# One eight-core graph-network kernel: GpSimd adds the exponentials of the first attention layer, sums are inverted where they stand, and the step tables are set anew

## The chip, the cores and the metric

The kernel runs on the eight cores of one Trainium2 chip. Each core takes two of the sixteen graphs and there is no traffic between cores. The metric is the device time in microseconds (us) of the slowest core. Each core has TensorE (PE in the profile; its weight loads are PEld), VectorE (DVE), ScalarE (ACT), GpSimd (POOL) and SyncE (SP, which here only issues DMAs). Every engine works through its own program in order, and waits on semaphores.

## The reference

Four graph layers follow each other, each on a normalised and rectified copy of `x`, each added to `x`. The change is in the first; its loops are shared by the others only in two small places.

```python
for layer in (L0, L1, L2, L3):
    h = maximum(layernorm(x), 0)          # x: (16, 512, 256)
    x = x + layer(h, adj)

def L0(h, adj):                           # 8 heads of 32
    q, k, v = heads(h @ Wq), heads(h @ Wk), heads(h @ Wv)
    scores = where(adj, q @ k.T / sqrt(32), -inf)
    out = softmax(scores) @ v
    return relu(out) @ Wo

def L1(x, adj):                           # three rounds
    for l in range(3):
        scores = leaky_relu(si[:, None] + sj[None, :] + attn_b[l])   # si, sj: rows of x @ attn_w
        h = layernorm(x + softmax(where(adj_or_eye, scores, -inf)) @ x)
        x = layernorm(h + gelu(h @ W1[l] + b1[l]) @ W2[l] + b2[l])
    return x
# L2: bilinear scores, softmax, product, elu.  L3: rank-1 scores as in L1, softmax, product, elu.
```

## The kernel before

A core's two graphs are called streams 0 and 1. The program of every engine falls into two parts: `heads`, which does the first layer of both streams, and `later`, which does all other layers, one thread for each stream.

**heads** is a loop over steps `i` from -24 to 73. Step `i` from 0 to 63 makes one tile of transposed scores: four groups `k` (0 and 1 of stream 0, 2 and 3 of stream 1) of sixteen tiles, four heads `q` times four tiles `j` of 128 columns. For a tile PE makes the scores and adds the mask in one of two banks `U` (L788, L790) and ACT writes the exponentials to one of eight slots of `PT` (L1205). Row maxima come earlier, from products at L775 that DVE reduces (L1438), four at a time at the steps in `QUADS_AT`. After four tiles `weigh` (L852) multiplies them by the values into bank `Y0` and, with a matrix of ones, sums them into bank `Y1`: four products each, one for each head, on 32 rows of the bank each, so the sums stand repeated 32 times. After the last `weigh` of a group ACT copies both banks to SBUF (L1256, L1257), PE turns the sums (`turn_sums`, L824), DVE inverts 16 columns of them (L1475), ACT spreads the inverses (L1261), PE turns them back (`spread_inverse`, L835), DVE multiplies (L1483), and ACT and DVE write the halves `hT_hi` and `hT_lo` that the output product reads. Tables of step numbers (`QUADS_AT`, `TOP_AT`, `QK_1_AT`, `STAT_1_AT`, `QUERY_AT`, `SPREAD_AFTER` and so on) say at which step each other piece of work stands.

From step 40 on, the string `ORDER` weaves the three threads on all engines alike: each digit lets stream 0, stream 1 or `heads` (digit 2) take its next step. In a layer of L1 a stream takes six steps of rank-1 scores (`r1`: two dot products on DVE, the spread of one of them on PE at L974, DVE's masked maxima at L1559, ACT's leaky rectifier and exponentials at L1288 and L1296), twelve steps `tail` (PE turns four tiles at L1012, ACT and DVE split them into halves at L1306 and L1584, PE weighs the rows, DVE adds them, L1594), a norm, a turn, and 22 steps `forward` (eight chunks: the up product, Gelu on ACT at L1328, the low half on DVE at L1636, the down product). Every engine follows the same string, so a step that is late on one engine holds back what stands behind it there, of whichever stream.

GpSimd has little to do: the low halves of the weights (`split`, L676), the reciprocal roots of the norms (L410), two diagonals (L403), the low half of a stream's `x` in each L1 layer (L717), and DMAs that cast weights (L669).

## Time and profile before

| what | us |
|---|---|
| median of three runs | 485.15 |
| lowest and highest | 484.24 and 487.56 |
| the profiled execution's own time | 483.02 |
| its span on core 7, the slowest | 481.3 |
| spans of the eight cores | 475.2 to 481.3 |

All times of instructions below are of core 7 in the one profiled execution, in us from the start of its span. It was 2.13 us faster than the median of the three runs. The page gives PE as busy for 394.5 us, 82% of the span, DVE 65%, ACT 53% and GpSimd 17%. Matmuls are pipelined, so a PE that is shown busy may still have room; how far apart its instructions begin says more than how long each is shown.

### The profile page before, as it was taken

The numbers are of one execution on the slowest core, as the hardware profiler recorded it, in microseconds if no ns is written. First come the engines' busy times: TensorE is split into PE (matmuls) and PEld (weight loads), VectorE is DVE, ScalarE is ACT, GpSimd is POOL, SyncE is SP. The second block draws the span as 40 slices with busy tenths as digits, with TensorE's granted clock in tenths as the row PEclk, the third lists the DMA queues.
The fourth block names the chain that finished last, engine by engine and source line by source line (L and its number), as shares of the span: only waits on it lengthen the run. The fifth ranks groups of instructions, "written<-read, shape, count | busy, mean of one in ns | idle before, by whom it ended". The sixth has DMA issues, their size and how long they took to land.

```text
span 481.3 us, 7556 instructions; the slowest of 8 cores (475.2 to 481.3 us)
## 1 busy us (share of the span) xinstructions
PE 394.5 (82%) x2666; PEld 250.0 (52%) x2666; DVE 312.5 (65%) x920; ACT 254.9 (53%) x464; POOL 79.6 (17%) x93
## 2 busy tenths in 40 slices
PE   6868987887987649988857997976899898799785
PEld 6433232225233546755646674655666564667464
DVE  5895744711663876467588648569835748888667
ACT  3333445442477265363657554575755354666685
POOL 4120603010401034041022500101110100110100
PEclk9886999988999958999969999998999999999699
DMA  7358797651010033120000200000000000000002
GB/s 201 125 155 189 231 172 148 77 105 25 25 64 1 1 40 108 30 88 1 0 1 7 39 1 1 1 1 0 2 1 1 1 0 2 0 1 1 1 1 87
DMA packets 22660, 23.33 MB, mean 48 GB/s; under 512 B 7120, under 2 KB 18528, under 8 KB 22368
## 3 DMA queue, kind: packets, MB, share of 16 engines
q1 hardware_dynamic: 18288, 19.57, 15.3%
q0 software_dynamic: 4208, 3.28, 5.2%
q8 instruction: 21, 0.34, 0.3%
q14 instruction: 15, 0.12, 0.1%
q10 hardware_dynamic: 128, 0.02, 0.0%
HBM read 22.96 MB, written 3.15 MB: 54 GB/s over the span
## 4 chain that ended last, share of the span: by engine, by line
PE 59%; DVE 19%; ACT 12%; issue 7%; DMA 1%; POOL 1%; ACTq 0%; SPq 0%; POOLq 0%; DVEq 0%
PE Y L852 6%; PE U L423 5%; PE U L425 5%; PE U L424 5%; PE Y L423 4%; PE Y L425 4%; PE Y L424 4%; PE G L423 3%; PE G L424 3%; PE G L425 3%; PE U L788 3%; PE U L790 2%; ACT probs L1296 2%; DVE arena L1656 2%; DVE arena L1584 2%
## 5 line engine op out<-in xcount | busy, mean ns | idle before, releaser
L1636 DVE TENSOR_TENSOR arena<-U,arena 128x512 f16<-128x512 f32 x48 | 33.2, 691 | 63.2 <-ACT U L1328 63.0
L1328 ACT ACTIVATE arena<-U,b_col 128x512 f16<-128x512 f32 x48 | 33.0, 687 | 64.2 <-PE Y L425 54.5
L1205 ACT ACTIVATE arena<-U 128x512 f32<-128x512 f32 x64 | 36.5, 597 | 52.2 <-PE U L790 51.6
L410 POOL TENSOR_TENSOR rstd<-ve,minus_half 128x4 f32<-128x4 f32 x20 | 20.2, 1012 | 244.5 <-DVE mean_neg L540 244.5
L423 PE MATMUL Y<-weights_hi,arena 128*128 128x256 f16 x192 | 52.3, 272 | 1.7 <-ACT arena L1328 1.7
L425 PE MATMUL Y<-weights_hi,arena 128*128 128x256 f16 x192 | 52.3, 273 | 0.0
L424 PE MATMUL Y<-weights_lo,arena 128*128 128x256 f16 x192 | 52.3, 273 | 0.0
L423 PE MATMUL U<-hT_hi,weights_hi 128*128 128x512 f16 x112 | 43.2, 386 | 7.1 <-DVE arena L1636 3.7
L423 PE MATMUL G<-arena 128*128 128x256 f16 x160 | 44.5, 278 | 2.3 <-DVE arena L1594 1.8
L424 PE MATMUL G<-arena 128*128 128x256 f16 x160 | 44.5, 278 | 0.0
L425 PE MATMUL G<-arena 128*128 128x256 f16 x160 | 44.5, 278 | 0.0
L424 PE MATMUL U<-hT_lo,weights_hi 128*128 128x512 f16 x112 | 43.2, 386 | 0.0
L425 PE MATMUL U<-hT_hi,weights_lo 128*128 128x512 f16 x112 | 43.2, 385 | 0.0
L1012 PE MATMUL P<-ident,probs 128*128 128x128 f32 x160 | 25.7, 293 | 17.2 <-DVE arena L1584 14.5
L1584 DVE TENSOR_TENSOR arena<-P,arena 128x512 f16<-128x512 f32 x40 | 27.3, 684 | 8.1 <-ACT arena L1306 7.7
L1328 ACT ACTIVATE U<-U,b_col 128x512 f32<-128x512 f32 x48 | 31.4, 653 | 0.0
L1012 PEld LDWEIGHTS P<-ident,probs 128*128 128x128 f32 x160 | 19.8, 151 | 21.6 <-issue 16.5
L1306 ACT ACTIVATE arena<-P 128x512 f16<-128x512 f32 x40 | 22.6, 587 | 9.9 <-PE P L1012 9.8
L676 POOL TENSOR_TENSOR weights_lo<-arena,weights_hi 128x512 f16<-128x512 f32 x20 | 23.1, 1179 | 26.6 <-DMA arena<-in_L_gnn_W 15.5
L790 PE MATMUL U<-probs,ident_bf 128*128 128x512 bf16 x64 | 24.8, 388 | 0.0
L423 PEld LDWEIGHTS Y<-weights_hi,arena 128*128 128x128 f16 x192 | 18.8, 98 | 7.5 <-ACT arena L1328 2.2
L1296 ACT ACTIVATE probs<-probs,less_top 128x512 f32<-128x512 f32 x32 | 22.6, 712 | 0.0
(261 smaller groups left out, 915.4 us busy)
## 6 DMA issues: line engine op xcount, KB each, us to landing
arena<-in_L_gnn_W SPq DMA_DIRECT2D x5, 1024.0 KB, 6.3
weights_hi<-in_L_gnn_W POOLq DMA_DIRECT2D x6, 512.0 KB, 7.2
qk_parts<-arena SPq DMA_DIRECT2D x8, 256.0 KB, 3.5
arena<-qk_parts SPq DMA_DIRECT2D x12, 128.0 KB, 2.9
x<-in_x SPq DMA_DIRECT2D x2, 512.0 KB, 8.1
z<-in_adj SPq DMA_DIRECT2D x1, 1024.0 KB, 10.5
probs<-in_adj SPq DMA_DIRECT2D x1, 1024.0 KB, 7.1
mask_self<-in_L_gnn_W SPq DMA_DIRECT2D x1, 1024.0 KB, 10.1
```

The source lines that it names most:

```text
L423: nc.tensor.matmul(dst, ah, bh, start=start, stop=False, skip_group_check=True)
L424: nc.tensor.matmul(dst, ah, bl, start=False, stop=False, skip_group_check=True)
L425: return nc.tensor.matmul(dst, al, bh, start=False, stop=stop, skip_group_check=True)
L676: nc.gpsimd.tensor_tensor(lo, src, hi, ALU.subtract).then_inc(w_lo, 1)
L790: nc.tensor.matmul(bank[:, :], ident_bf[:, :], MASK_T[s][:, j, :], start=False, stop=True, skip_group_check=True).then_inc(sT_ps, 1)
L852: last = nc.tensor.matmul(bank[DK * q:DK * q + DK, :], w, PT[:, (HG * n + q) % (2 * HG), :], start=(j == 0), stop=(j == NT - 1))
L1012: last = nc.tensor.transpose(PB[t % 2][:, j * P:j * P + P], PR[:, s, t, j * P:j * P + P], ident[:, :])
L1205: nc.scalar.activation(PT[:, i % (2 * HG), :], U[i % 2][:, :], ACT.Exp, scale=SCALE)\
L1296: nc.scalar.activation(PR[:, s, t, :], PR[:, s, t, :], ACT.Exp, bias=less_top[:, s, t:t + 1], accum_out=RSUM[:, s, 0, t:t + 1]).then_inc(p ...
L1328: nc.scalar.activation(dst, U[c % 2][:, :], ACT.Gelu, bias=b1_col[:, l, c:c + 1]).then_inc(g_ready[s], 1)
L1584: v.tensor_tensor(PTL[:, i, :], PB[i % 2][:, :], PTH[:, i, :], ALU.subtract)\
L1636: v.tensor_tensor(GL[:, c % 2, :], U[c % 2][:, :], GH[:, c % 2, :], ALU.subtract)\
```

## The change

In groups 1, 2 and 3 (`ADDED`) the ones-products of `weigh` are gone. GpSimd adds the exponentials instead: one 128 by 512 addition for each tile with `j` of 1 to 3, twelve for a group, 36 in all, into four sums `ACC` (one for each head) that lie in the weight blocks of the second L1 layer. `gather` then multiplies the four sums by the ones, once for each head, into `Y1`. Group 0 keeps its ones-products. In all four groups the sums stay in `Y1`, DVE inverts them there in four pieces of 128 columns at the steps in `INVERT_AFTER`, and the product with the values is made there too; `turn_sums`, `spread_inverse` and ACT's copies for them are gone. ACT now also waits for the additions before it overwrites a slot of `PT`.

Since `ACC` needs the room, the cast of that layer's up weights moves to step 73 and its splits into stream 0's first `forward`; the next two sets of splits move on as well. The step tables and `ORDER` are new. Outside the first layer, GpSimd's low half of `x` now waits until DVE has finished the small operations of the same `r1`, and the reciprocals of the row sums are made four at a time in one instruction (10 in place of 40).

```diff
-QUADS_AT = (0, 4, 8, 11, 14, 17, 20, 23, 26, 29)
+QUADS_AT = (0, 5, 7, 11, 14, 15, 19, 21, 24, 28)
...
-TOP_AT = (-6, 9, 21, 33)
-SPREAD_AFTER = (TAKE_AFTER + 4, TAKE_AFTER + 3, TAKE_AFTER + 4, TAKE_AFTER + 3)
+VALUES_AFTER = 6
+TAKE_AFTER = 19
+TOP_AT = (-6, 9, 19, 33)
+GATHER_AFTER = 19
+INVERT_AFTER = ((1, 2, 3, 5), (1, 1, 3, 4), (2, 4, 5, 5), (3, 3, 3, 4))
+SPREAD_AFTER = tuple(TAKE_AFTER + steps[-1] for steps in INVERT_AFTER)
+ADDS = HG * (NT - 1)
+ADDED = (1, 2, 3)
...
-STAT_1_AT = -8
-NORM_1_AT = -6
+STAT_1_AT = -16
+NORM_1_AT = -7
...
-QUERY_AT = FIRST_WOVEN - 2
+QUERY_AT = 32
...
-ORDER = ("22222222220022022022220220222022022022000200020022210011010111010011110001101110",
...
+ORDER = ("22222202222022002020220022000222000000202022002222222220100101111100100011101011",
...
+        ACC = [W[:, W_UP + 1, 2 * N * i:2 * N * i + 2 * N].bitcast(F32) for W in (WH, WL) for i in range(2)]
...
+                def add_tile(b):
...
+                    k, _, _, q, j = col_tile(b)
+                    if j:
+                        n = added_by(b)
+                        pool.wait_ge(exp_done, b + 1)
+                        if j == 1 and n > HG:
+                            pool.wait_ge(sums_ps, ADDED.index(k))
+                        if n > HG:
+                            pool.wait_ge(added, n - HG)
+                        sofar = PT[:, (b - HG) % (2 * HG), :] if j == 1 else ACC[q]
+                        nc.gpsimd.tensor_tensor(ACC[q], sofar, PT[:, b % (2 * HG), :], ALU.add).then_inc(added, 1)
...
                 def rank1(s, use):
                     yield from idle(4)
+                    pool.wait_ge(small_done[s], SMALL * use + SMALL)
                     lower_x(s, use)
...
-                        for blk, at in ((W_DOWN + 1, (0, 0, 6)), (W_UP + 2, (0, 0, 16)), (W_DOWN + 2, (0, 1, 8))):
+                        for blk, at in ((W_UP + 1, (0, 0, 1)), (W_DOWN + 1, (0, 0, 12)), (W_UP + 2, (1, 0, 2)),
+                                        (W_DOWN + 2, (0, 1, 8))):
...
+                    def gather(k):
...
                         s, g = divmod(k, 2)
+                        pe.wait_ge(added, added_by(TILES * (k + 1) - 1))
+                        free.wait("Y1")
+                        for q in range(HG):
+                            last = nc.tensor.matmul(YB[1][DK * q:DK * q + DK, :], ones[:, 0:DK], ACC[q], start=True, stop=True)
+                        last.then_inc(sums_ps, 1)
+                        free.by("Y1", (o_lo[s], g + 1))
...
-                        for bank, name in ((YB[0], "Y0"), (YB[1], "Y1")):
+                        for bank, name in ((YB[0], "Y0"), (YB[1], "Y1"))[:1 if k in ADDED else 2]:
...
+                            if i >= 2 * HG and group_of(i - 2 * HG)[0] in ADDED:
+                                act.wait_ge(added, added_by(i - 2 * HG))
...
+                        for k in range(GROUPS):
+                            for c in range(NT):
+                                if i == TILES * k + TAKE_AFTER + INVERT_AFTER[k][c]:
+                                    dve.wait_ge(*sums_of(k))
+                                    cols = YB[1][:, c * P:c * P + P]
+                                    v.reciprocal(cols, cols).then_inc(sum_inv, 1)
...
-                            dve.wait_ge(p_ready[s], NT * use + i + 1)
-                            v.reciprocal(RINV[:, s, 0, i:i + 1], RSUM[:, s, 0, i:i + 1]).then_inc(rinv_ready[s], 1)
+                        if i == 1:
+                            dve.wait_ge(p_ready[s], NT * (use + 1))
+                            v.reciprocal(RINV[:, s, 0, :], RSUM[:, s, 0, :]).then_inc(rinv_ready[s], 1)
```

Line numbers below are those of each kernel's own file; those of the changed one are higher by 13 to 33. Before the change, PE's program at the end of the second group (steps 34 to 36) reads as follows; `Y0` is the bank of the values' products, `Y1` that of the sums, and `SUMS` lies in `weights_lo`.

```order
L824 MATMUL P0<-ident,weights_lo 128x128 x4
L788 MATMUL U0<-weights_hi,weights_lo 128x512
L790 MATMUL U0<-probs,ident_bf 128x512
L788 MATMUL U1<-weights_hi,weights_lo 128x512
L790 MATMUL U1<-probs,ident_bf 128x512
L852 MATMUL Y0<-arena,weights_hi 32x512 x4
L852 MATMUL Y1<-arena,ones 32x512 x4
L835 MATMUL P1<-ident,weights_lo 128x128 x4
```

In the changed kernel PE's program around the same place (steps 35 to 38) has the gather of the four sums, whose inputs in `weights_hi` and `weights_lo` are `ACC`, and no turns.

```order
L821 MATMUL U1<-weights_hi,weights_lo 128x512
L823 MATMUL U1<-probs,ident_bf 128x512
L857 MATMUL Y1<-weights_hi,ones 32x512 x2
L857 MATMUL Y1<-weights_lo,ones 32x512 x2
L821 MATMUL U0<-weights_hi,weights_lo 128x512
L823 MATMUL U0<-probs,ident_bf 128x512
```

Two turns and the ones-products of each `weigh` left this stretch; one gather came in, and it stands between two scores.

At the end of `heads` PE's program before the change has the last `weigh`, and then stream 0's turned tiles (L1012) between the two turns of the sums; stream 0's four row products follow, and stand around stream 1's output product.

```order
L852 MATMUL Y0<-arena,weights_hi 32x512 x4
L852 MATMUL Y1<-arena,ones 32x512 x4
L1012 MATMUL P0<-ident,probs 128x128 x4
L824 MATMUL U0<-ident,weights_lo 128x128 x4
L1012 MATMUL P1<-ident,probs 128x128 x4
L835 MATMUL U1<-ident,weights_lo 128x128 x4
```

In the changed kernel stream 0's tail has ended by then (its last rows, L436 to L438, stand ahead of the last `weigh`); the gather is followed directly by stream 1's output product (`hT_hi1`).

```order
L436 MATMUL G1<-arena 128x256
L437 MATMUL G1<-arena 128x256
L438 MATMUL G1<-arena 128x256
L874 MATMUL Y0<-arena,weights_hi 32x512 x4
L857 MATMUL Y1<-weights_hi,ones 32x512 x2
L857 MATMUL Y1<-weights_lo,ones 32x512 x2
L436 MATMUL Y0<-weights_hi,hT_hi1 128x256
```

Stream 0's first layer of L1 moved ahead, by nine of the 34 woven steps of `heads` at its first turned tile, and its first `forward` now stands right behind `heads`.

On ACT the first Gelus of stream 0's first `forward` stood, before, behind stream 1's exponentials of the same layer; only turned tiles of stream 1 (L1306) stand among them.

```order
L1306 ACTIVATE arena<-P1 128x512
L1328 ACT_TABLE_LOAD
L1328 ACTIVATE arena<-U0,b1_col 128x512
L1328 ACTIVATE U0<-U0,b1_col 128x512
L1328 ACTIVATE arena<-U1,b1_col 128x512
L1306 ACTIVATE arena<-P0 128x512
```

Now stream 1's rectifiers (L1303) and exponentials (L1311) stand among the Gelus (L1343), with two further table loads.

```order
L1343 ACT_TABLE_LOAD
L1343 ACTIVATE arena<-U0,b1_col 128x512
L1294 ACTIVATE arena<-arena 128x1024
L1303 ACTIVATE probs<-probs,small 128x512 x4
L1343 ACTIVATE U0<-U0,b1_col 128x512
L1343 ACTIVATE arena<-U1,b1_col 128x512
L1311 ACT_TABLE_LOAD
L1311 ACTIVATE probs,rsum<-probs,less_top 128x512 x4
L1343 ACT_TABLE_LOAD
L1343 ACTIVATE U1<-U1,b1_col 128x512
```

The second half of the first Gelu waits there for what stream 1's `r1` still has to bring.

## Rows read from the trace of the kernel before

**Rows 1.** The page: its head and part 1, busy us by engine.
```profile
span 481.3 us, 7556 instructions; the slowest of 8 cores (475.2 to 481.3 us)
PE 394.5 (82%) x2666; PEld 250.0 (52%) x2666; DVE 312.5 (65%) x920; ACT 254.9 (53%) x464; POOL 79.6 (17%) x93
```
**Rows 2.** Stretches: length; PE, PEld, DVE, ACT, POOL busy; clock; DMA share; GB/s.
```profile
69.50:121.40 51.90, 41.92 (x262) 18.30 (x262) 18.71 (x52) 23.29 (x43) 6.42 (x10) 0.93 0.54 94
121.40:149.50 28.10, 24.80 (x160) 7.52 (x157) 17.74 (x47) 17.89 (x33) 8.80 (x10) 1.00 0.12 39
149.50:162.10 12.60, 11.11 (x97) 8.57 (x98) 6.70 (x16) 7.00 (x17) 0.00 (x0) 1.00 0.00 1
162.10:181.40 19.30, 7.64 (x43) 6.53 (x41) 15.75 (x58) 9.69 (x19) 5.19 (x5) 0.66 0.24 28
181.40:213.20 31.80, 30.93 (x216) 21.78 (x216) 17.02 (x46) 16.04 (x26) 10.91 (x11) 0.94 0.27 73
```
**Rows 3.** The chain that ended last, end of group 0: start, us, what.
```profile
76.59 0.50 ACT weights_lo L1256
...
77.13 0.65 PE P L824 x4
...
79.17 1.85 PE Y L852 x16
```
**Rows 4.** PE's waits from 69.5 to 149.5: us, times, longest.
```profile
PE P L824 <- ACT weights_lo L1256: 3.3, 2, 1.7
...
PE G L423 <- DVE weights_lo L1458: 2.1, 1, 2.1
PE P L775 <- DVE hT_lo L1485: 1.4, 1, 1.4
```
**Rows 5.** ACT's timeline at steps -6 and -5, and in the first forward.
```profile
34.01 1.09 ACT L497 ACTIVATE y<-x,shift,rstd 128x256 f32<-128x256 f32 x2 [4.91 <-POOL shift L416]
35.01 0.25 ACT L1215 ACTIVATE tops<-P 16x128 f16<-16x128 f32 x1
...
184.19 1.28 ACT L1328 ACT_TABLE_LOAD   x1 [2.10 <-PE U L425]
```
**Rows 6.** GpSimd's subtractions by line (ns min/median/max), and one of its timeline.
```profile
L676 POOL TENSOR_TENSOR weights_lo<-arena,weights_hi x20: 1141/1148/1393, 76.3 to 272.1; 128x512 f16<-128x512 f32 x20
L676 POOL TENSOR_TENSOR weights_lo<-mask_self,weights_hi x4: 1149/1161/2737, 53.9 to 58.8; 128x512 f16<-128x512 f32 x4
...
144.29 2.13 POOL L717 TENSOR_TENSOR arena<-arena 128x1024 f16<-128x1024 f32 x1
```
**Rows 7.** DVE's reciprocals by line: ns min/median/max, shapes.
```profile
L1475 DVE RECIPROCAL sum_inv<-P x2: 257/258/258, 77.8 to 102.4; 128x16 f32<-128x16 f32 x2
...
L1587 DVE RECIPROCAL rinv<-rsum x40: 151/153/159, 154.4 to 474.5; 128x1 f32<-128x1 f32 x40
```
**Rows 8.** DVE's timeline: stream 0's norm and small operation, stream 1's norm.
```profile
125.40 4.68 DVE L548 TENSOR_SCALAR arena<-x,mv,rstd 128x256 f32<-128x256 f32 x4 [1.17 <-POOL rstd L410]
...
144.47 1.97 DVE L1567 SCALAR_TENSOR_TENSOR small<-small 128x4 f32<-128x4 f32 x1
...
165.21 1.38 DVE L548 TENSOR_SCALAR arena<-x,mv,rstd 128x256 f32<-128x256 f32 x4 [0.41 <-POOL rstd L410]
```
**Rows 9.** The chain that ended last, from the end of heads on.
```profile
148.92 0.25 ACT arena L1205
...
155.68 0.11 PE G L423
...
161.40 0.70 DVE x L1496
...
178.24 0.89 ACT probs L1296 x3
...
181.39 0.59 PE U L423
...
213.24 0.38 PE U L423
```

More of the change, by code:

```diff
@@ L184, in build @@
         ZS = [Z, PR[:, 2, :, :]]
-        SUMS, VALUES = (WL[:, W_UP + 2, 2 * N * i:2 * N * i + 2 * N].bitcast(F32) for i in range(2))
+        VALUES = WL[:, W_UP + 2, 0:2 * N].bitcast(F32)
+        ACC = [W[:, W_UP + 1, 2 * N * i:2 * N * i + 2 * N].bitcast(F32) for W in (WH, WL) for i in range(2)]
         JUNK = [W[:, W_TAIL, 3 * 512:4 * 512].bitcast(BF16) for W in (WH, WL)]
@@ L816, in turn_top @@
                         free.by("P1", (top_ready, k + 2))
-                    def turn_sums(k):
-                        pe.wait_ge(taken, 2 * k + 1)
-                        banks, name = sum_banks(k)
-                        free.wait(f"{name}0")
-                        for c in range(NT):
-                            last = nc.tensor.transpose(banks[0][:, c * P:c * P + P], SUMS[:, c * P:c * P + P], ident[:, :])
-                        last.then_inc(inv_ps, 1)
-                        free.by(f"{name}0", (sum_inv, 3 * k + 1))
-                    def spread_inverse(k):
-                        s, g = divmod(k, 2)
-                        pe.wait_ge(sum_inv, 3 * k + 2)
-                        banks, name = sum_banks(k)
-                        free.wait(f"{name}1")
-                        for c in range(NT):
-                            last = nc.tensor.transpose(banks[1][:, c * P:c * P + P], SUMS[:, c * P:c * P + P], ident[:, :])
-                        last.then_inc(inv_ps, 1)
-                        free.by(f"{name}1", (o_lo[s], g + 1))
+                    def gather(k):
+                        s, g = divmod(k, 2)
+                        pe.wait_ge(added, added_by(TILES * (k + 1) - 1))
[4 more added lines that the diff above has]
+                        free.by("Y1", (o_lo[s], g + 1))
                     def weigh(n):
@@ L855, in weigh @@
                         if j == NT - 1:
-                            free.by("Y0", (taken, 2 * k + 2))
-                            free.by("Y1", (taken, 2 * k + 1))
+                            free.by("Y0", (taken, k + 1))
+                            if k not in ADDED:
+                                free.by("Y1", (o_lo[s], g + 1))
                     def output(s):
@@ L1479, in heads @@
                             s, g = divmod(k, 2)
[L1480 to L1482 removed]
+                            dve.wait_ge(sum_inv, inverted(k) + NT)
+                            dve.wait_ge(taken, k + 1)
+                            out = YB[1]
                             v.tensor_tensor(out[:, :], VALUES, out[:, :], ALU.mult).then_inc(sum_inv, 1)
```

87 lines of the change are left out of this document (38 added, 49 removed).

## The prediction

> **What bounds the kernel now.** The page first: PE is busy 82% of the span, and no other engine over 65% [rows 1]. The table of stretches then shows where that share is not PE's limit [rows 2]. From the sixteenth tile of `heads` to the last (69.5 to 149.5) PE is busy 66.7 of 80.0 us. In the next 12.6 us it turns sums, finishes stream 0's tail and makes stream 1's output. Then, from 162.1 to 181.4, it is busy 7.6 of 19.3 us at 0.66 of its clock: stream 1's rank-1 scores and stream 0's norm both run on DVE and ACT, and nothing is left to multiply. From 181.4, where stream 0's first `forward` begins, to 213.2, where stream 1's does, it is busy 30.9 of 31.8 us. So there are three places to gain: PE work in `heads`, PE's waits there, and the hole behind it. The list of PE's waits names the second: 3.3 us for ACT's copy of the sums at the turns, 1.4 us for DVE's `hT_lo` behind them, 2.1 us in the query products [rows 4]; the chain at the end of group 0 shows why, since the turn waits for a copy that stands behind others on ACT [rows 3]. From 213.2 on both streams follow one weave on all engines, and I take it that a forward that starts earlier carries the rest with it.
>
> **The sum** starts from the profiled execution's own 483.0 us; the median of the runs is 2.1 us above that, and I add it back at the end.
>
> *Ahead of step 0: -1.0.* ACT's half of stream 1's norm waits 4.91 us for GpSimd and ends just ahead of the copy of the row tops, on which the first scores wait through a DMA [rows 5]. With stream 1's statistics eight steps earlier the copy can leave up to its 1.1 us sooner. Ends 0 and -1.1.
>
> *Steps 16 to 40: -11.0.* One `weigh` of sixteen records takes 1.85 us [rows 3], half of it ones: 0.93. Five of them lose the ones here (groups 1 and 2): -4.6. The turns of two groups, four at 0.65 [rows 3]: -2.6. Their waits, 3.3 and 1.4 [rows 4]: -4.7. The query products now stand two steps apart and at step 32, with scores and a `weigh` between them; of the 2.1 us [rows 4] I take 2.0 as gone, and nothing if the two still collide: -2.0. One gather of four products comes in, as long as the ones of a `weigh`: +0.9. New waits +2.0, with ends 0 and 5: the gather stands three scores behind its group's last exponential and waits for GpSimd's last addition, and DVE's inversions stand among the row maxima that free PE's banks.
>
> The additions are not in the trace (two float32 inputs and a float32 output). The nearest rows are subtractions of the same 128 by 512 with one half input, 1.15 us each, and the longest is 2.13 us for twice the columns [rows 6]. I take 1.15, the same element count; ends 1.15 and 2.13. Twelve make 13.8 us for a group, which lasts 27 us before the change (48 tiles in 80.0 us [rows 2]). They lie beside PE and ACT; what shows is the lag at a gather. Ahead of them on GpSimd's queue stand the splits of the first down weights, which begin at 76.3 [rows 6], and, in groups 2 and 3, stream 0's reciprocal root, a diagonal and the 2.13 us of L717; ACT may run eight tiles ahead before it waits for them.
>
> An inversion of 128 columns is not in the trace either. From 1 column (0.153) to 16 (0.258) DVE takes 7.0 ns a column [rows 7]; so 0.153 + 127 x 0.0070 = 1.04 us, four for a group: 4.2 us. The ends are 0.7 and 1.2: the rows differ in their source too, SBUF and PSUM. DVE is busy 18.7 of 51.9 us there [rows 2], so in groups 0 to 2 they are covered; if DVE is late, PE's banks for the row products pay for it.
>
> *Step 41 to the end of heads: +6.1.* Out: seven sets of ones, -6.5, and four turns, -2.6. In: two gathers, +1.9, and of stream 0's tail two row products of twelve instructions at 0.11 [rows 9], +2.6, which stood behind stream 1's output before. The chain behind the last exponential changes: a copy of 0.50, two turns of 0.65 [rows 3], 16 columns of 0.26 [rows 7] and a spread, taken as long as the copy, made 2.6 us; now there is GpSimd's last addition, 1.15, and four inversions in a row, 4.2: +2.7. The gather is counted already.
>
> The largest term is what stream 0 costs by standing earlier. Its chain from statistics to exponentials took stream 1 17.0 us with nothing beside it (162.1 to 179.1) [rows 9]. In stream 0 it must now fit into 12 steps of `heads` where it had 17; a tile takes 28.1 / 23 = 1.22 us there [rows 2], near 1.0 without ones, so 12 to 14 us. Beside GpSimd's additions the chain is longer, too: stream 0's norm took 4.68 us with splits running, stream 1's 1.38 without, and a small operation took 1.97 beside L717 [rows 8]. With 3.3 of that, 1.8 of the small one, and the 4.2 us of group 2's inversions standing in the middle of it on DVE, 26 us against 13. The surplus is a wait of PE at stream 0's row scores and first turned tiles, with all later scores behind it: +8.0, between 2 (17 against 14, less slack) and 16. I take the middle, since some of the additions and inversions fall into holes of the chain.
>
> The Trainium skill bears on this place. Its page "SBUF — State Buffer", section "Who interferes with whom", says that GpSimd and a DVE instruction with two SBUF inputs, or in a two-port mode, exclude each other for a whole instruction. The 4.68 us agree. By that rule dot products are held too, and the sum would take the 16.
>
> `heads` ends with stream 1's added output, at 161.4 + 0.7 [rows 9]; now at 162.1 - 1.0 - 11.0 + 6.1 = 156.2.
>
> *From there to stream 1's first forward: -5.0.* It took 51.1 us (162.1 to 213.2). Stream 0's forward now begins some 6 us behind `heads` and runs beside stream 1's `r1`. Stream 1's exponentials end 17.0 us after `heads` as before, later by what stands between: stream 0's norm, `tT` and `hT_lo` on DVE, two Gelus and two more table loads of 1.28 [rows 5] on ACT, some 4 of about 7 us: 21. Of PE's 30.9 us [rows 2] some 6 (three up products, one down) are done by then; 25 remain. 46 against 51: -5.0. Ends 0 and -9.
>
> *The rest: -1.0.* Thirty reciprocals of 0.15 us less on DVE [rows 7], and the 1.97 us become short, as GpSimd waits now [rows 8]. Most of it lies beside PE; ends 0 and -3. The later weights cost nothing while each split's DMA has landed; their cover is one forward long.
>
> Together -1.0 - 11.0 + 6.1 - 5.0 - 1.0 = -11.9: 483.0 - 11.9 = 471.1, and with the 2.1 us **473**.
>
> **Rivals.**
> - *The waits do not come back.* Stream 0's chain fits (-6) and the first forward hides stream 1 (-4): 463. For it: DVE and ACT are idle half of the time in `heads` [rows 2]. Against: every step of the chain waits for another engine.
> - *Stream 0's chain is late and stream 1's too*: +8 on the wait, no gain behind `heads` (+5): 486. For it: the 4.68 us [rows 8], and that the second half of the first Gelu now stands behind stream 1's rectifiers. The Trainium skill's section named above, on the shared port, would make it the likelier one.
> - *The clock.* PE's work gets thinner, and it ran at 0.66 of its clock where it was busy 40% [rows 2]. If 16 us more of PE work fall to 1.2 GHz, they take 8 us longer: 481.
> - *Slower: GpSimd becomes the bound.* From about 78, behind the turn at 77.1 [rows 3], to the last exponential (149.5) it has 71 us, and some 10 us of other work (15.2 busy [rows 2], less four splits that move out); 36 additions fit if each takes under 1.7 us. At 2.13 [rows 6], because each is held by DVE as DVE is held by it, they end at 78 + 76.7 + 10 = 164.7; the gather (0.9), four inversions (4.2) and 5.5 for product, halves, output and addition (four steps of about 0.7 and 24 products of 0.11) end `heads` at 175.3, 13.2 later than now; with -5 and -1 behind it 490.2 + 2.1 = 492. For it: one split of 2.74 us [rows 6]. Against: nineteen of twenty near 1.15.
> - *It does not do what it says*: ACT's new wait for the additions or DVE's inversions hold the scores, so PE's saving turns into waits of the same length. That is the second case with another cause, and has its time.
>
> **How the numbers follow.** The forecast 0.45, the waits not coming back 0.20, late chains 0.16, the clock 0.11, GpSimd as the bound 0.08. A run of this kernel tells a change from none at about 1%, so faster is below 480.3 and slower above 490.0. Faster: nearly all of the forecast (0.44), all of the second (0.20), and half of the clock's: 0.70. Slower: the last, and a little of the late chains: 0.09. Same, with most of the late chains: 0.21. The range reaches from 462 to 485: down to the second case, up to just short of the third, which leaves out some 0.2.
>
> **What would show it.** Right: additions near 1.15 us and inversions near 1.04; no wait of PE for the sums' copies; the last exponential near 143, `heads` over near 156, stream 0's first forward at about 162 and stream 1's near 202; two table loads more. Wrong: additions above 1.7 us, PE waits of over 16 us at stream 0's row scores and turned tiles, more than 30 us at 1.2 GHz between 60 and 200, or a stretch from stream 1's first forward to the end that is not 268 us long, as it is now, within 3.

## The result, and the profile after

The changed kernel takes 480.13 us (median of 4 runs, 479.81 to 480.91) where the kernel before, beside it, took 485.48 (484.24 to 487.56): a ratio of 0.9888, 95% interval [0.9851, 0.9925]. The forecast was 473. The profiled execution took 479.85 us, 3.2 less than that of before (483.02), which lay 2.5 below the median given here. Below, a median is of all runs of a kernel; ratios leave out runs in which half of the chip was disturbed, which would move the median of e11 by 1.3 us (to 478.16) and no other's by more than 0.8.

The page's head and part 1, as in [rows 1]: PE lost 5 us of work, GpSimd gained 43.

```profile
span 478.1 us, 7423 instructions; the slowest of 8 cores (474.8 to 478.1 us)
PE 389.7 (82%) x2562; PEld 242.8 (51%) x2562; DVE 324.5 (68%) x902; ACT 253.1 (53%) x458; POOL 122.9 (26%) x129
```

The stretches of [rows 2] in the changed kernel (core 1, the slowest): tile 16 to tile 41, to the last exponential, to the end of `heads`, to stream 0's first up product, to stream 1's. The columns are those of [rows 2].

```profile
66.30:116.10 49.80, 41.76 (x233) 18.67 (x234) 23.71 (x54) 20.69 (x38) 26.54 (x26) 0.86 0.43 97
116.10:151.90 35.80, 29.52 (x172) 12.27 (x170) 26.46 (x60) 21.74 (x42) 26.35 (x24) 0.90 0.00 1
151.90:165.00 13.10, 6.75 (x46) 3.57 (x44) 7.84 (x18) 2.19 (x5) 3.40 (x5) 0.87 0.24 42
165.00:169.20 4.20, 1.09 (x8) 0.87 (x9) 4.01 (x15) 2.23 (x3) 1.68 (x2) 1.00 0.00 0
169.20:211.10 41.90, 35.31 (x232) 24.59 (x233) 25.02 (x75) 25.47 (x41) 13.35 (x13) 0.88 0.33 76
```

`heads` ends at 165.0, later than before (162.1) and not at 156. Stream 0's first up product follows 4.2 us behind it (19.3 before), and stream 1's 46.1 us behind it (51.1 before). So the hole behind `heads` gave what was forecast, and what is missing is lost in `heads`. PE's clock tells part of it: from tile 16 on it was 0.86 to 0.90, where it had been 0.93 and 1.00.

The waits of PE from 66.3 to 165: us, times, longest. Those for the sums' copies [rows 4] are gone; waits for `hT_lo`, the last step of DVE's chain behind the inversions, are the longest now.

```profile
PE Y L436 <- DVE hT_lo L1501: 5.6, 1, 5.6
PE U L821 <- ACT arena L1227: 4.4, 7, 1.5
PE G L436 <- DVE hT_lo L1501: 3.1, 1, 3.1
PE Y L857 <- POOL weights_lo L702: 1.8, 1, 1.8
PE P L994 <- DVE small L1517: 1.8, 1, 1.8
```

What the new operations take, by line (ns min/median/max, first and last start):

```profile
L702 POOL TENSOR_TENSOR weights_hi<-weights_hi,arena x12: 1262/1269/1274, 86.9 to 149.6; 128x512 f32<-128x512 f32 x12
L702 POOL TENSOR_TENSOR weights_lo<-weights_lo,arena x12: 1262/1270/1307, 90.5 to 152.0; 128x512 f32<-128x512 f32 x12
...
```
```profile
L1492 DVE RECIPROCAL Y<-Y x16: 901/930/967, 75.9 to 157.0; 128x128 f32<-128x128 f32 x16
```

The last four inversions begin with the gather's end and stand alone on DVE's timeline, and the 5.6 us are PE's wait for them and the three steps behind them:

```profile
154.49 3.40 DVE L1492 RECIPROCAL Y<-Y 128x128 f32<-128x128 f32 x4 [0.22 <-PE Y L857]
157.93 0.70 DVE L1499 TENSOR_TENSOR Y<-weights_lo,Y 128x512 f32<-128x512 f32 x1
159.29 0.69 DVE L1501 TENSOR_TENSOR hT_lo<-Y,hT_hi 128x512 f16<-128x512 f32 x1 [0.66 <-ACT hT_hi L1283]
```

One core is one draw: in the profiled execution of before, the time at 1.2 GHz between tile 16 and the end of `heads` differs from core to core between 0 and 10.2 us. The table therefore has means over the eight cores of each profiled execution, in us. "Full" is PE's busy time with the time at 1.2 GHz counted half, "clock" the other half, "idle" the rest. What a level costs, PE's rows of the changed kernel show: the same `weigh` at 1.2 GHz and at 2.4 (1.94 and 1.07 us, so a half counts the clock a little too high).

```profile
79.58 1.94 PE L874 MATMUL Y<-arena,tT 128*32 128x512 f32 x8
...
86.62 1.07 PE L874 MATMUL Y<-arena,tT 128*32 128x512 f32 x8
```

| stretch | before | after | forecast for the difference |
|---|---|---|---|
| start to the first score | 39.7 | 40.1 | -1.0 |
| tiles 0 to 16 | 30.1 | 25.5 | 0 |
| tiles 16 to 41 | 50.3 | 48.2 | -11.0 |
| tiles 41 to 63 | 26.9 | 34.5 | with the next, +6.1 |
| tile 63 to the end of `heads` | 13.9 | 14.4 | |
| to stream 1's first low half (L1636, L1653) | 54.3 | 49.2 | -5.0 |
| from there to the end | 263.4 | 264.0 | -1.0 |
| tile 16 to the end of `heads`: full + clock + idle | 74.2 + 2.0 + 14.8 = 91.0 | 67.2 + 8.5 + 21.4 = 97.1 | |

PE has 7.0 us less to do there (9.6, but for 2.6 us of stream 1's value projection that the new tables bring in from tiles 0 to 16), and pays 6.5 us more for the clock and 6.6 more in waits. The stretches add up to -2.7 us, the difference of the two executions' core means; the medians differ by 5.4, and no trace shows the rest.

### The profile page after: what moved, and what is told of

Same layout as the page of the kernel before. It is cut to its first block, busy times and chain, and to the rows that moved or that the text cites. A ratio compares the mean times of both kernels' runs of the same rounds, so it can differ in the third digit from the quotient of the medians.

```text
span 478.1 us, 7423 instructions; the slowest of 8 cores (474.8 to 478.1 us)
## 1 busy us (share of the span) xinstructions
PE 389.7 (82%) x2562; PEld 242.8 (51%) x2562; DVE 324.5 (68%) x902; ACT 253.1 (53%) x458; POOL 122.9 (26%) x129
## 4 chain that ended last, share of the span: by engine, by line
PE 40%; issue 18%; DVE 17%; ACT 13%; POOL 7%; DMA 5%; SPq 0%; POOLq 0%; ACTq 0%; DVEq 0%
PE U L436 4%; PE G L436 4%; PE G L437 4%; PE G L438 4%; PE U L438 4%; PE U L437 4%; DMA weights_hi<-in_L_gnn_W 3%; PE Y L436 3%; PE Y L438 3%; PE Y L437 3%; POOL weights_lo L689 2%; PE P L1032 2%; DVE arena L1673 2%; ACT U L1343 2%; ACT probs L1311 2%
## 5 line engine op out<-in xcount | busy, mean ns | idle before, releaser
L1653 DVE TENSOR_TENSOR arena<-U,arena 128x512 f16<-128x512 f32 x48 | 33.2, 691 | 63.1 <-ACT U L1343 62.9
L1343 ACT ACTIVATE arena<-U,b_col 128x512 f16<-128x512 f32 x48 | 32.9, 686 | 63.6 <-PE Y L438 56.6
L436 PE MATMUL Y<-weights_hi,arena 128*128 128x256 f16 x192 | 52.3, 273 | 2.0 <-DVE arena L1653 1.2
L436 PE MATMUL U<-hT_hi,weights_hi 128*128 128x512 f16 x112 | 44.0, 393 | 11.0 <-DVE arena L1653 6.0
L438 PE MATMUL Y<-weights_hi,arena 128*128 128x256 f16 x192 | 52.3, 273 | 0.0
L436 PE MATMUL G<-arena 128*128 128x256 f16 x160 | 45.7, 285 | 2.1 <-DVE arena L1611 2.1
L437 PE MATMUL G<-arena 128*128 128x256 f16 x160 | 45.7, 286 | 0.0
L438 PE MATMUL G<-arena 128*128 128x256 f16 x160 | 45.6, 285 | 0.0
L438 PE MATMUL U<-hT_hi,weights_lo 128*128 128x512 f16 x112 | 44.0, 393 | 0.0
L1343 ACT ACTIVATE U<-U,b_col 128x512 f32<-128x512 f32 x48 | 31.3, 652 | 0.0
L689 POOL TENSOR_TENSOR weights_lo<-arena,weights_hi 128x512 f16<-128x512 f32 x20 | 23.2, 1181 | 31.3 <-DMA arena<-in_L_gnn_W 25.5
L748 POOL TENSOR_TENSOR arena<-arena 128x1024 f16<-128x1024 f32 x6 | 12.8, 2128 | 66.1 <-DVE less_top L1585 66.1
L823 PE MATMUL U<-probs,ident_bf 128*128 128x512 bf16 x64 | 26.9, 420 | 0.0
L436 PEld LDWEIGHTS U<-hT_hi,weights_hi 128*128 128x128 f16 x112 | 11.1, 99 | 26.3 <-issue 10.9
```

The source lines that it names most:

```text
L436: nc.tensor.matmul(dst, ah, bh, start=start, stop=False, skip_group_check=True)
L437: nc.tensor.matmul(dst, ah, bl, start=False, stop=False, skip_group_check=True)
L438: return nc.tensor.matmul(dst, al, bh, start=False, stop=stop, skip_group_check=True)
L689: nc.gpsimd.tensor_tensor(lo, src, hi, ALU.subtract).then_inc(w_lo, 1)
L823: nc.tensor.matmul(bank[:, :], ident_bf[:, :], MASK_T[s][:, j, :], start=False, stop=True, skip_group_check=True).then_inc(sT_ps, 1)
L1343: nc.scalar.activation(dst, U[c % 2][:, :], ACT.Gelu, bias=b1_col[:, l, c:c + 1]).then_inc(g_ready[s], 1)
```

## Experiments

Theory at the start: the thinner PE runs at 1.2 GHz, and that gives the saving back (the third rival, 481, has the time that was measured). Rival: PE waits for chains on the other engines, and the clock only follows. All ratios are against the kernel before, timed beside each; intervals are 95%.

**e1: PE kept busy in its waits.** Products that nobody reads, at six places such as this one:

```diff
-                        pe.wait_ge(added, added_by(TILES * (k + 1) - 1))
-                        free.wait("Y1")
+                        busy(YB[1], "Y1", 8 if k == 2 else 0)
+                        pe.wait_ge(added, added_by(TILES * (k + 1) - 1))
```

> The changed kernel with products that nobody reads (Wo by Wo, 128x512, into a bank that is free just then) put ahead of six waits of PE in heads: 12 at the second row tops, 5 at step 24, 14 ahead of stream 0's output product, 8 ahead of the gather of group 2, 8 ahead of stream 0's first rank-1 scores, 24 ahead of stream 1's output product. The clock theory (PE's thinner work in heads runs at 1.2 GHz for 17 to 24 us from tile 16 to the end of heads where it was 0 to 10 before, and that gives back some 6 us): the half-clock time there falls under 10 us and heads end 4 to 7 us earlier, 474 to 476 us. The rival, the chain theory (the saved PE work turned into waits for DVE, ACT and GpSimd, and the clock only falls because PE waits): the half-clock time falls, the waits grow by as much, heads end within 1.5 us of where they did, 479 to 481 us.

Measured: 477.86 us, 0.9845 [0.9811, 0.9879]. From tile 16 to the end of `heads` the clock of the slowest core went from 0.88 to 0.96, as the two rows show (changed kernel, then e1), and the cores' mean time at 1.2 GHz from 19.2 to 5.1 us.

```profile
66.30:165.00 98.70, 78.03 (x446) 34.51 (x446) 58.01 (x132) 44.62 (x84) 56.28 (x54) 0.88 0.25 55
```
```profile
69.30:163.10 93.80, 85.97 (x517) 38.62 (x517) 58.41 (x136) 44.79 (x84) 56.47 (x54) 0.96 0.24 53
```

The stretch became 3.4 us shorter (97.1 to 93.7) though 6.2 us of clock were won: nearly half of that went into longer waits, counting filler as waiting. This lies between the two theories, and the gain in time is within the intervals.

**e2: no additions.** All groups keep their ones-products.

```diff
-ADDED = (1, 2, 3)
+ADDED = ()
-INVERT_AFTER = ((1, 2, 3, 5), (1, 1, 3, 4), (2, 4, 5, 5), (3, 3, 3, 4))
+INVERT_AFTER = ((1, 1, 2, 2), (1, 1, 2, 2), (1, 1, 2, 2), (1, 1, 2, 2))
...
```

> The changed kernel with no group added by GpSimd: all four groups keep their ones-products (48 more, some 11 us of PE at full clock) and there are no gathers (3 less, 2.8 us); the inversions stand earlier, since the sums of a group must be gone before the next group's first sum. The clock theory: PE is fuller, half-clock time from tile 16 to the end of heads falls to 10 us or less, so the 8 us more of products cost only 1 to 4 us: 481 to 484 us. The chain theory: PE was waiting anyway, and the waits for the additions and the last one before the gather are gone: 477 to 480 us. The prediction's own price (0.93 us for each four ones-products): 487 us or more.

Measured: 490.48 us, 1.0102 [1.0059, 1.0145]. PE has 6.5 us more at full clock than in the changed kernel, yet was longer at 1.2 GHz (28.2 us against 19.2). So a fuller PE did not bring a fuller clock here. The time is the one that the prediction's own price gave (487 or more), but it is no price of the additions alone. A group's first ones-product now waits for bank `Y1`, which holds the group before until its `hT_lo`, a wait that the changed kernel does not have (66 to 173 us, slowest core; us, times, longest):

```profile
PE Y L875 <- DVE hT_lo L1502: 7.2, 3, 4.1
```

Additions, gathers and the place of the inversions together are worth some 2% under these tables.

**e3: the old tables and ORDER** under additions, gathers and inversions.

```diff
-VALUES_AFTER = 6
-TAKE_AFTER = 19
+VALUES_AFTER = HG + 1
+TAKE_AFTER = TILES + 2
...
-ORDER = ("22222202222022002020220022000222000000202022002222222220100101111100100011101011",
+ORDER = ("22222222220022022022022220220222022022022000200020022210011010111010011110001101110",
...
```

> The changed kernel with the step tables and the ORDER string of the kernel before: additions, gathers and inversions in the bank stay, what is undone is where all other work stands (stream 0's first layer of L1 is again behind). The clock theory: PE's work is as thin under the old tables, so it also falls to 1.2 GHz for 15 us or more between tile 16 and the end of heads; the early exponentials of stream 0 are lost too: 481 to 485 us. The chain theory: the new place of stream 0's first layer is what makes PE wait and the old place takes that away: heads end earlier than 162, 475 to 480 us.

Measured: 494.55 us, 1.0170 [1.0126, 1.0213]. Tiles 16 to 63 are shorter (75.5 us against 82.7, since stream 0's tail is not among them), but the end of `heads` takes 21.3 us and the stretch behind it 55.8. Neither expectation holds: under the old tables the additions, gathers and inversions cost time.

**e4: the ones-products issued for nothing.**

```diff
-                        for bank, name in ((YB[0], "Y0"), (YB[1], "Y1"))[:1 if k in ADDED else 2]:
+                        for bank, name in ((YB[0], "Y0"), (YB[1], "Y1"))[:1 if k in ADDED and j == 0 else 2]:
...
```

> The changed kernel with 36 of the 48 ones-products of groups 1 to 3 issued all the same (those of the second to fourth weigh of each group, into bank Y1 ahead of the gather, which overwrites them), additions and gathers as before: PE does 8.4 us more at full clock, and nothing else changes. The prediction's own price: 487 to 489 us. The clock theory: half-clock time falls by 7 us or more in heads and pays for part of it, 481 to 484 us. The chain theory: the products fill waits, 479 to 481 us, whatever the clock.

Measured: 484.93 us, 0.9995 [0.9971, 1.0018]. The nine sets of four, 8.4 us by the prediction's price, cost 1.07% of 485, 5.2 us: 0.58 us a set, not 0.93, and not nothing. From tile 16 to the end of `heads` PE has 7.1 us more work at full clock, and the stretch is 3.4 us longer: 2.8 us came back from the clock (8.5 to 5.7) and only 0.9 from the waits. Here a fuller PE did have a fuller clock.

**e5: eight additions for a group**, the last four tiles' sums by PE.

```diff
-ADDS = HG * (NT - 1)
+ADDS = HG * (NT - 2)
...
+                        for q in range(HG):
+                            last = nc.tensor.matmul(YB[1][DK * q:DK * q + DK, :], ones[:, 0:DK], PT[:, (TILES * (k + 1) - HG + q) % (2 * HG), :],
+                                                    start=False, stop=True)
...
```

> The changed kernel with eight additions for a group in place of twelve: the tiles with j = 3 are summed by PE itself, by four more ones-products in each gather (12 in all, 2.8 us), so the gather no longer waits for the additions of the last four tiles; ACT's slots of those tiles wait for the gather. If GpSimd's lag is what PE waits for (1.84 us at the gather of group 2, and the last additions that end 1.3 us behind the last exponential): 477 to 479.5 us. If the products on PE are what counts: 480.5 to 482 us.

Measured: 478.30 us, 0.9868 [0.9837, 0.9900]. Tiles 41 to 63 took 30.5 us against 34.5, with no time at 1.2 GHz; the ratio alone does not part it from the changed kernel. The norm of stream 0 shows a part of why. First DVE's row in the changed kernel, then GpSimd's additions beside it, then DVE's norm in e5, where GpSimd stands still:

```profile
123.51 4.17 DVE L561 TENSOR_SCALAR arena<-x,mv,rstd 128x256 f32<-128x256 f32 x4 [3.46 <-POOL rstd L423]
```
```profile
123.39 1.27 POOL L702 TENSOR_TENSOR weights_hi<-weights_hi,arena 128x512 f32<-128x512 f32 x1
124.63 2.58 POOL L702 TENSOR_TENSOR weights_lo<-weights_lo,arena 128x512 f32<-128x512 f32 x2
```
```profile
122.72 1.38 DVE L561 TENSOR_SCALAR arena<-x,mv,rstd 128x256 f32<-128x256 f32 x4 [2.24 <-POOL rstd L423]
```

Beside three additions, four of DVE's instructions take 2.8 us longer, and PE's wait at stream 0's row scores (1.8 us above) is gone in e5. PE's wait at the gather (1.8) is gone too, but for another reason: the gather no longer needs the last four additions. Of PE's 4.0 us in tiles 41 to 63, 2.8 are the clock's and 2.3 idle time, against 1.1 of added work. The Trainium skill, page "SBUF — State Buffer", section "Who interferes with whom", says that a DVE instruction in a two-port mode and GpSimd shut each other out for a whole instruction, whoever comes first, and counts `tensor_scalar` among those that can be in one. The trace agrees for DVE, though it does not show the mode. GpSimd lost nothing here (1.25 to 1.31 us for all additions), but it did in the kernel before: the split of 2.74 us [rows 6] began at 53.89, beside this instruction, and the next three took 1.15 to 1.16:

```profile
53.57 2.04 DVE L518 TENSOR_SCALAR mask<-probs 128x2048 bf16<-128x2048 int32 x1
```

**e6: no inversions.**

```diff
-                                    v.reciprocal(cols, cols).then_inc(sum_inv, 1)
+                                    v.tensor_scalar(cols, cols, 1.0, None, ALU.mult).then_inc(sum_inv, 1)
```

> The changed kernel with each of the sixteen inversions (0.93 us) replaced by a multiplication by 1 of the same 128 columns in place, some 0.2 us; the sums are not inverted, so the output is not the reference's. If DVE's inversions hold PE at stream 0's output product (3.1 us of waiting), in stream 0's chain and at the end of heads: heads end 5 to 8 us earlier, 472 to 475 us. If only the four at the end of heads show: 2.9 us, 476.5 to 478 us.

Measured: 474.01 us, 0.9780 [0.9741, 0.9819], apart from the changed kernel's interval: 1.08% or 5.2 us less. In the profiled execution, the fastest of the six (471.88), tile 16 to the end of `heads` is 8.5 us shorter, 6.1 of them in tiles 16 to 41, where the clock is full without any filler (slowest core, to tile 41 and to the end of `heads`):

```profile
69.70:111.30 41.60, 35.33 (x232) 16.97 (x233) 18.48 (x54) 20.36 (x38) 25.85 (x26) 1.00 0.45 111
111.30:157.90 46.60, 36.41 (x216) 15.90 (x214) 28.33 (x78) 23.93 (x46) 30.46 (x29) 0.89 0.08 12
```

PE's work in the first is that of the changed kernel. Of the 6.1 us, 4.0 are the clock's and 2.1 idle time, although only DVE's instructions were changed. So in these tiles the chain comes first: PE waits for DVE, its clock falls behind the waits (in the changed kernel it is 1.2 GHz from 111.8 to 115.2, right behind the 3.1 us wait for `hT_lo` that ends at 111.8), and that costs more than the waits themselves.

**e7: the two small edits alone**, in the kernel before.

```diff
+                    pool.wait_ge(small_done[s], SMALL * use + SMALL)
                     lower_x(s, use)
...
-                            v.reciprocal(RINV[:, s, 0, i:i + 1], RSUM[:, s, 0, i:i + 1]).then_inc(rinv_ready[s], 1)
+                        if i == 1:
+                            dve.wait_ge(p_ready[s], NT * (use + 1))
+                            v.reciprocal(RINV[:, s, 0, :], RSUM[:, s, 0, :]).then_inc(rinv_ready[s], 1)
...
```

> The kernel before with the two small edits outside the first layer alone: reciprocals of the row sums four at a time (10 in place of 40), and GpSimd's low half of x behind DVE's small operations. The prediction's term: 1.0 us off (0 to 3). The rival: nothing, or up to 1 us on, since GpSimd's late low half is what stream's products wait for.

Measured: 482.47 us, 0.9949 [0.9924, 0.9975]: 2.5 us, nearly half of the whole change's gain. The run does not part the two edits. The stretch from the end of `heads` to stream 1's first low half is 1.6 us shorter (52.7 against 54.3); DVE's small operation that took 1.97 us [rows 8] is now short:

```profile
145.91 0.16 DVE L1568 SCALAR_TENSOR_TENSOR small<-small 128x4 f32<-128x4 f32 x1
```

**e8: filler at nine places, with eight additions.** To e1's (some of its counts smaller) and e5's edits three places are added; against e1, for one of them:

```diff
-                    for _ in range(8 if (s, use) == (0, 0) else 0):
+                    for _ in range(9 if use == 0 else 0):
```

> The changed kernel with the short additions (eight a group), the idle products ahead of six waits in heads as tried before, and such products at three more waits behind heads: 10 ahead of stream 0's first up product, 9 ahead of stream 1's first rank-1 scores, 12 ahead of the third up product. The clock theory: half-clock time from tile 16 to stream 1's first forward falls from some 29 us to under 12, 473 to 476 us. The chain theory: the waits grow instead, 477 to 479 us.

Measured: 481.05 us, 0.9934 [0.9898, 0.9971], against 0.9868 for e5. It is slower than either theory expected. The time at 1.2 GHz in tiles 16 to the end of `heads` fell to 2.1 us (12.4 in e5), and that stretch did not get shorter (94.6 us; 93.7 in e5), even in the profiled execution, which is the fastest of the twelve (477.58). But filler is work too. In tiles 41 to 63, where e5 had no time at 1.2 GHz, it cost 3.2 us (33.7 against 30.5). In the rest of the stretch, where it won 4.4 us of clock, the time fell by 2.2. Behind `heads`, up to stream 1's first low half, 3.3 us of clock won bought 0.2 (49.0 against 49.1). So a full clock bought by idle products does not pay here; the run does not show that the clock costs nothing.

**e9 and e10: a narrow inversion**, without and with e5's edit.

```diff
+                        for c in range(NT):
+                            for q in range(HG):
+                                n = c * HG + q
+                                last = nc.tensor.matmul(YB[1][:, n:n + 1], ACC[q][:, c * P:c * P + P], ones[:, 0:1], start=(n == 0),
+                                                        stop=(n == NT * HG - 1), skip_group_check=True)
...
```

> The changed kernel with another inversion for groups 1 to 3: the gather makes the sums as 16 columns of 128 (sixteen products with one column of ones, 128 columns of the added exponentials as the weights), DVE inverts those 16 columns in one instruction of some 0.26 us in place of four of 0.93, ACT spreads them as in the kernel before, and PE turns them back (four turns). PE gets some 2 us more for a group, DVE 3.5 us less. If it is DVE's time in the inversions that holds heads: the end chain is 1 to 2 us shorter, the waits at the output products too, 475 to 478.5 us. If the products on PE and a chain over four engines cost as much: 480 to 483 us.

> The narrow inversion of the run above together with eight additions for a group, the fourth tile of each head in the gather (32 products of one column in place of 16, 2.4 us more of PE for a group). If inversions on DVE and GpSimd's lag are separate costs: both gains add up, 474 to 477 us. If the small products on PE eat it: 479 to 482 us.

Measured: 489.05 us, 1.0095 [1.0056, 1.0133], and 505.44 us, 1.0437 [1.0386, 1.0487]. From tile 16 to the end of `heads` idle time fell (15.7 us in e9 against 21.4), but PE has 8.7 us more work and pays 4.3 more for the clock: the sixteen one-column products cost more than I priced them. They hold PE from 102.62 to 107.87, 5.25 us where a gather takes 1.06, and in the middle of them PE falls to 1.2 GHz though it issues without a gap (1.60 and 6.80 us, all of it busy):

```profile
102.60:104.20 1.60, 1.60 (x16) 1.58 (x15) 0.20 (x1) 1.32 (x3) 0.00 (x0) 0.99 0.00 0
104.20:111.00 6.80, 6.80 (x29) 4.42 (x32) 1.34 (x3) 2.01 (x5) 2.35 (x6) 0.50 0.00 0
```

So they say little about inversions.

**e11: the mask copy at step 34**, with eight additions.

```diff
-COPY_MASK_AT = (LAST_TILE - 28, LAST_TILE - 6)
+COPY_MASK_AT = (LAST_TILE - 30, LAST_TILE - 6)
```

> The changed kernel with eight additions for a group, and stream 0's mask copy two steps earlier on DVE and GpSimd, step 34 in place of 36, where DVE stands idle between the two query products (98.9 to 103.5); at step 36 the copy (0.68 us) stands ahead of the four inversions of group 1, and GpSimd waits 8.4 us for it. If the inversions of group 1 on DVE are what PE's wait at stream 0's output product (3.1 us) hangs on: 0.5 to 1.5 us less than with eight additions alone, 476.5 to 478 us. If not: the same as with eight additions alone, 478 to 479 us.

Measured: 479.50 us, 0.9820 [0.9775, 0.9865]. Of the kernels that leave nothing out it has the lowest ratio here, below the changed kernel and e5, though its interval still touches theirs. Tiles 16 to 41 took 46.2 us (cores 0 to 3) against 48.1 in e5; PE's wait at stream 0's output product is 1.7 us (2.2 in e5, 3.1 in the changed kernel).

**e12, e13, e14: group 0, 1 or 3 alone without inversions.** For e12 (e13 and e14 have `k != 1` and `k != 3`):

```diff
-                                    v.reciprocal(cols, cols).then_inc(sum_inv, 1)
+                                    if k:
+                                        v.reciprocal(cols, cols).then_inc(sum_inv, 1)
+                                    else:
+                                        v.tensor_scalar(cols, cols, 1.0, None, ALU.mult).then_inc(sum_inv, 1)
```

> The changed kernel with the four inversions of group 0 alone replaced by multiplications by 1 (0.29 us in place of 0.93; the first group's sums are not inverted, so the output is not the reference's). These stand between row maxima on DVE. If the row maxima's delay is what costs from tile 16 to 41: that stretch is 3 us or more shorter and the time 476 to 478 us. If the inversions ahead of the output products cost (groups 1 and 3): within 1 us of the changed kernel, 479 to 480.5 us.

> The changed kernel with the four inversions of group 1 alone replaced by multiplications by 1 (that group's sums are not inverted, so the output is not the reference's). Without any inversions tiles 16 to 41 took 6.0 us less, without those of group 0 1.5 us less. If the rest is group 1's, which stand in a row behind the query product and ahead of stream 0's output product: 3 to 5 us off that stretch, and 475.5 to 477.5 us. If it takes both groups together (DVE's load, not one place): 1 to 2 us off, 478 to 479.5 us.

> The changed kernel with the four inversions of group 3 alone replaced by multiplications by 1 (that group's sums are not inverted, so the output is not the reference's). They stand at the end of heads with nothing of PE beside them: 4 x (0.93 - 0.29) = 2.6 us off from the last tile to the end of heads. If heads' end sets the rest: 477 to 478 us. If the hole behind heads takes it up: 479.5 to 480.5 us.

Measured: 479.25 us, 0.9862 [0.9824, 0.9900]; 477.65 us, 0.9888 [0.9857, 0.9919]; 477.91 us, 0.9897 [0.9865, 0.9929]. By ratio none differs from the changed kernel: 2 us are too little for that. The traces place the cost: tiles 16 to 41 took 46.7 us without group 0's (1.5 less) and 45.0 without group 1's (3.2 less); tile 63 to the end took 11.0 without group 3's (3.4 less). Together 8.1, near e6's 8.5. Group 1's stand like this on DVE, in the changed kernel and then, as multiplications, in e13:

```profile
105.08 0.69 DVE L1473 SCALAR_TENSOR_TENSOR weights_lo<-G,weights_hi 128x512 f16<-128x512 f32 x1 [1.47 <-ACT weights_hi L1256]
105.69 0.68 DVE L539 COPY mask_self<-mask 128x2048 bf16<-128x2048 bf16 x1
106.29 3.39 DVE L1492 RECIPROCAL Y<-Y 128x128 f32<-128x128 f32 x4
109.72 0.70 DVE L1499 TENSOR_TENSOR Y<-weights_lo,Y 128x512 f32<-128x512 f32 x1
111.08 0.69 DVE L1501 TENSOR_TENSOR hT_lo<-Y,hT_hi 128x512 f16<-128x512 f32 x1 [0.66 <-ACT hT_hi L1283]
```
```profile
107.56 0.89 DVE L1495 TENSOR_SCALAR Y<-Y 128x128 f32<-128x128 f32 x4
108.48 0.70 DVE L1502 TENSOR_TENSOR Y<-weights_lo,Y 128x512 f32<-128x512 f32 x1
```

Ahead of them stand the low half of the query product and the mask copy, and they begin 1.4 us behind the gather's end (104.86). PE's scores cover the first part of the chain; PE's output product stands in order behind its end, and PE waited 3.1 us for it (1.5 in e13). Of the 3.2 us that e13 gained there, 1.9 are the clock's and 1.4 idle time.

**e15: the query products eight and ten steps later**, with e11's edits.

```diff
-QUERY_AT = 32
+QUERY_AT = 42
```

> The kernel with eight additions and the earlier mask copy, and the query products moved from steps 32 and 34 to 42 and 44, behind stream 0's output product. On DVE group 1's four inversions no longer stand behind two waits for these products (4 to 5 us each). If it is the start of those inversions that PE's 2 to 3 us wait at stream 0's output product hangs on: the wait goes and tiles 16 to 41 lose some 5 us of products and 2 us of waiting, of which the 5 us come back later: 474.5 to 477.5 us. If the query products do as much harm in the thinner stretch of stream 0's chain: 478 to 481 us.

Measured: 481.69 us, 0.9955 [0.9914, 0.9996], worse than e11. Tiles 16 to 41 lost the products (31.1 us of full work against 36.4) but no waiting (7.6 us against 7.4), and tiles 41 to 63 took 38.7 us against 31.2, so the products did more harm there. The output product waits 1.7 us for the chain in both: the inversions begin on the gather's end with (105.71, behind 105.64, in e11) and without (102.50, behind 102.43) the query products ahead of them. So in e11 those products no longer held their start, and what is left of the wait is the chain's own length.

## Why the prediction was wrong, point by point

- *Ahead of step 0, -1.0*: +0.4 on the cores' mean, whose starts differ by several us in either kernel; no effect is shown. Not in the sum at all: tiles 0 to 16 are 4.6 us shorter, of which 2.6 are the value projection that moved on; the other 2.0 stood in no term and are luck.
- *Steps 16 to 40, -11.0*: -2.1, or -4.7 without that projection. **The step that failed is the cost of the inversions, "so in groups 0 to 2 they are covered".** The duration was right (1.04 forecast; 0.90 to 0.97 measured). The cover was argued from DVE's busy share, 18.7 of 51.9 us, an average over the stretch, with +2.0 (0 to 5) for all new waits. What counts is the chain: gather, four inversions, product, `hT_hi`, `hT_lo`, output product in PE's order. With multiplications in place of group 1's the stretch is 3.2 us shorter, of group 0's, which stand between row maxima, 1.5, of all of them 6.1, beyond the end of 5. Two thirds of it (4.0) is PE's clock behind the waits, which stood in no term. Only group 2's are covered: tiles 41 to 63 are the same without them (34.5).
- *The ones-products at 0.93 for each four*: PE lost about the work that was forecast (9.6 of 10.9 us from tile 16 to the end of `heads`, without the projection), but it is worth less as time. Issued for nothing (e4) the products cost 0.58 a set, since PE's clock was fuller with them.
- *The waits, -4.7 and -2.0*: those for the copies are gone, but PE's idle time in tiles 16 to 41 went from 10.0 to 8.7 us only, as the wait at stream 0's output product grew from 2.1 [rows 4], where it was for the query product's low half to leave the bank, to 3.1 for `hT_lo`, and waits on ACT and DVE took the rest.
- *Step 41 to the end, +6.1*: +8.1. The additions were priced well (1.15; 1.25 to 1.31), though 2.13 was not the longest row near them: [rows 6] has a split of 2.74 of the same size. The end chain was priced well too: group 3's inversions, forecast at 4.2, took 3.4 in a row. The *wait for stream 0's earlier chain*, +8 with ends 2 and 16, shows as 3.7 us more idle and 2.8 of clock in tiles 41 to 63; e5 takes 4.0 us of that back with four additions fewer, which leave GpSimd idle beside the norm and the gather without a wait.
- *From heads' end, -5.0*: -5.1, with the two further table loads, as ACT's timeline has them:

```profile
180.19 1.28 ACT L1311 ACT_TABLE_LOAD   x1
...
184.44 1.28 ACT L1343 ACT_TABLE_LOAD   x1
```

But e7 shows that 1.6 of it came from the small edits, which the forecast put into the last term.
- *The rest, -1.0*: +0.6 in that stretch; the small edits together gave 2.5 us, all of it that can be placed lying before stream 1's first forward.

Of the tests named ahead: additions and inversions near their price, no waits for copies, two loads more, and 267.0 us from stream 1's first up product to the end (268 within 3) came true; the last exponential (151.9, not 143), the end of `heads` and both first forwards (169.2, not 162; 211.1, not 202) did not. One of the signs of being wrong came: between 60 and 200 us the slowest core of the changed kernel spent 34.1 us at 1.2 GHz, over the 30 named (29.4 in the mean of the cores; before, 23.9 and 21.3). **The clock rival** gave 481, and 14.9 us more at 1.2 GHz against its 16: it has the time, and 6.5 us of clock are part of the loss. Its reason, thinner work, holds in part at most: e6 leaves PE's work as it is and takes away 3.9 of the 8.5 us that the clock costs, e2 has more work and more time at 1.2 GHz, and the fillers won little (e1) or nothing (e8) in time; only e4 speaks for it. GpSimd as the bound is out (1.26 us each). The last rival, that inversions turn PE's saving into waits, was the nearest; I gave it no chance of its own.

What stays open: how e2's loss is shared between ones-products and the wait for `Y1`; why all inversions together cost more in tiles 16 to 41 (6.1 us) than groups 0 and 1 one by one (4.7); and how much of the clock's cost in tiles 41 to 63 a fuller PE would take away.

## What to carry to other kernels

Do not cover work by the average busy share of its engine: follow the row from what it waits for to who waits for it, and if the consumer stands in order on the bounding engine, the wait counts, in the middle of the program as at its end. Here the lower clock behind a wait cost more than the wait. When an engine that waits falls to a lower clock, fill its waits in one experiment and shorten the chain in another before calling the clock the cause, and count the filler's own time. Two small edits that ride along in a large change deserve a run of their own: here they were worth almost half.

## What the runs showed of the hardware

An inversion of 128 columns in PSUM takes DVE 0.90 to 0.97 us, four in a row 3.4, where four multiplications of the same shape in a row take 0.9 (e13). Beside three additions on GpSimd four DVE instructions over SBUF took 4.17 us where they take 1.38 beside none, and a DVE operation of four columns beside a GpSimd subtraction took 1.97 us where it took 0.16 in e7. Products of one column with 128 by 128 float32 weights take 0.11 us a record at 2.4 GHz (e9), and PE's clock was halved while it issued them without a gap. With multiplications in place of the inversions and PE's work unchanged, PE's clock stayed full in tiles 16 to 41 (1.00 against 0.86, e6).
